# Four 512-column products per step, into an unused PSUM bank, in the loop of an attention recurrence

## The edit

A helper issues products of a 128x128 block of `toep` with its first 512 columns into PSUM bank 6, which nothing reads. Two are issued in each step ahead of the wait for `d_rdy`, and two behind the last location product of the step. The sum of the softmax moves from bank 6 into a free column of bank 1.

```diff
-        SW, EB, AT, SE = bank[1][:, 0:B], bank[3], bank[4], bank[6][0:B, 0:1]
+        SW, EB, AT, SE = bank[1][:, 0:B], bank[3], bank[4], bank[1][0:B, B:B + 1]
...
+            def keep_busy(n):
+                for _ in range(n):
+                    t.matmul(bank[6][:, :], toep[:, 0:P], toep[:, 0:512], start=True, stop=True)
...
                             t.matmul(GT[:, q, 2, :], ws3[:, k, (q + 1) * P:(q + 2) * P], sst[:, :], start=False, stop=(q == 1 and k == 2))
 
+                    keep_busy(2)
                     t.wait_ge(s["d_rdy"], l + 1)
...
                     locations(range(U1, U2)).then_inc(s["loc_b"], 1)
+                    keep_busy(2)
```

## The program it belongs to

```python
def step(carry, tgt):
    s, c, alpha = carry
    f = lax.conv_general_dilated(alpha, conv_w, (1,), 'SAME', ...)
    e = jnp.einsum('a,bta->bt', va, jnp.tanh(enc_proj + (s @ Wa_s.T)[:, None, :]
                                           + jnp.einsum('bft,af->bta', f, Wa_f) + ba))
    e = jnp.where(mask, e, jnp.float32(-1e+30))
    alpha_new = jax.nn.softmax(e, axis=1)[:, None, :]
    g = jnp.einsum('bt,btd->bd', alpha_new[:, 0], hbatch)
    y = jnp.tanh(g @ L_gy_w.T + L_gy_b + s @ L_sy.T) @ L_yy_w.T + L_yy_b
    rec = tgt @ L_ys.T + s @ L_ss.T + g @ L_gs_w.T + L_gs_b
    ig, fg, cg, og = jnp.split(rec, 4, axis=1)
    c_next = _sig(fg) * c + _sig(ig) * jnp.tanh(cg)
    s_next = _sig(og) * jnp.tanh(c_next)
    return ((s_next, c_next, alpha_new), y)
```

## Baseline

| | before |
|---|---|
| time, median of 3 runs | 1449.51 us (1444.97 to 1455.3) |
| profiled execution: its time, its span | 1448.91 us, 1447.1 us |
| TensorE matmul busy, share of the span | 1109.5 us, 77% |
| VectorE, ScalarE busy | 647.7 us, 372.7 us |
| one step of the loop (L1081 at 303.26 to L1081 at 311.79 us) | 8.53 us |
| granted TensorE clock, mean of the execution | 0.75 |

### Profiler output for the unedited kernel

One profiled execution on the slowest core, in us unless ns is written; L12 is line 12 of the kernel. 1 busy time (PEld: TensorE's weight loads), 2 busy tenths in 40 slices (PEclk: granted clock), 3 DMA queues, 4 the chain that ended last, 5 costly groups with the idle time before them and its releaser, 6 DMA issues.

```text
span 1447.1 us, 37047 instructions
## 1 busy us (share of the span) xinstructions
PE 1109.5 (77%) x14135; PEld 734.9 (51%) x14135; DVE 647.7 (45%) x2253; ACT 372.7 (26%) x1198; POOL 223.8 (15%) x423
## 2 busy tenths in 40 slices
PE   3877777777777777878799999993177778988880
PEld 2566666667666666633344445441033334446560
DVE  5554455555554555347322222223668756422223
ACT  2222222222222222110122222220077710013330
POOL 0000000000000000004111111114622201012214
PEclk7755555555555555579999999997589979999995
DMA  7000000000000000111499999994400030139986
GB/s 204 6 0 0 0 0 0 0 0 0 0 0 0 0 0 0 44 59 44 167 338 357 354 367 361 336 367 135 132 1 0 0 145 23 36 110 332 321 286 191
DMA packets 63857, 170.67 MB, mean 118 GB/s; under 512 B 7957, under 2 KB 24213, under 8 KB 57174
## 3 DMA queue, kind: packets, MB, share of 16 engines
q1 hardware_dynamic: 53750, 137.30, 26.4%
q0 software_dynamic: 10080, 33.04, 7.9%
HBM read 143.54 MB, written 26.77 MB: 118 GB/s over the span
## 4 chain that ended last, share of the span: by engine, by line
PE 51%; DVE 23%; DMA 8%; ACT 7%; issue 6%; POOL 4%; SPq 2%; DVEq 0%; POOLq 0%; ACTq 0%
PE bank L1219 12%; PE bank L1088 6%; PE bank L1233 6%; DMA region<-in_w 5%; PE bank L1159 4%; PE bank L1109 4%; DVE encloc L487 3%; PE bank L1176 3%; DVE pact L508 3%; POOL hidT L840 3%; PE bank L1099 2%; PE bank L1065 2%; ACT prob L913 2%; ACT pact L981 2%; PE bank L1212 1%
## 5 line engine op out<-in xcount | busy, mean ns | idle before, releaser
L1219 PE MATMUL bank<-region,work 128*128 128x512 f32 (+1 forms) x624 | 234.1, 519 | 19.7 <-DMA region<-in_w 18.5
L1219 PEld LDWEIGHTS bank<-region,work 128*128 128x128 f32 x624 | 114.3, 193 | 99.1 <-issue 82.9
L694 DVE SCALAR_TENSOR_TENSOR ga<-gth,bank 128x256 f32<-128x256 f32 (+1 forms) x78 | 28.7, 368 | 255.7 <-ACT gth L951 255.7
L1088 PE MATMUL bank<-va,th 128*16 128x2 f32 x4096 | 133.7, 167 | 9.6 <-ACT th L911 0.2
L1088 PEld LDWEIGHTS bank<-va,th 128*16 128x16 f32 x4096 | 122.6, 103 | 30.9 <-ACT th L911 30.9
L1065 PE MATMUL bank<-al,region 128*128 128x16 f16 x2072 | 123.0, 175 | 19.9 <-DVE al L534 19.0
L833 POOL DMA_INDIRECT work<-hid_d,tli x78 | 74.3, 953 | 381.5 <-PE bank L1212 348.9
L1065 PEld LDWEIGHTS bank<-al,region 128*128 128x128 f16 x2072 | 108.2, 104 | 29.1 <-DVE al L534 27.4
L1233 PE MATMUL bank<-region,zT 128*128 128x512 f32 x250 | 121.0, 596 | 0.9 <-DVE zT L701 0.9
L1067 PE MATMUL bank<-al,region 128*128 128x16 f16 x2072 | 114.0, 174 | 0.0
L911 ACT ACTIVATE th<-pact 128x80 f32<-128x80 f32 (+2 forms) x320 | 79.0, 284 | 126.6 <-DVE pact L508 117.5
(11 more groups left out here) (223 smaller groups left out, 1677.0 us busy)
## 6 DMA issues: line engine op xcount, KB each, us to landing
region<-in_w SPq DMA_DIRECT2D x47, 1024.0 KB, 6.8
region<-in_w SPq DMA_DIRECT2D x78, 512.0 KB, 7.9
y_d<-work SPq DMA_DIRECT2D x78, 256.0 KB, 5.4
region<-in_w SPq DMA_DIRECT2D x31, 256.0 KB, 6.2
hid_d<-hid SPq DMA_DIRECT2D x16, 256.0 KB, 3.8
region<-in_s SPq DMA_DIRECT2D x3, 1024.0 KB, 4.9
xres<-in_x SPq DMA_DIRECT2D x8, 256.0 KB, 4.4
region<-comb_d SPq DMA_DIRECT2D x2, 1024.0 KB, 10.3
```

The source lines that it names most:

```text
L1088: ins = t.matmul(EB[0:B, 2 * u:2 * u + 2], th[:, u * B:(u + 1) * B], va2[:, :], start=False, stop=(u == NU - 1))
L1219: ins = t.matmul(bank[2 + b.par][:, 0:2 * I], xgT[b.par][:, c, :], wbuf1[b.slot][:, c, 0:2 * I], start=(c == 0), stop=(c == HC - 1))
```

## Expected

A dependent chain through four engines bounds each step, TensorE only at its short products. Gains of 0.3 us a step, 19 us in all, and 2 or 3 behind the loop gave about 1428; falling clock: 1434 us, range 1422 to 1470.

## Timing with the edit

Slower: a run takes 1.7% more time than it did.

The changed kernel takes 1473.49 us (median of 4 runs, 1468.62 to 1478.82), the kernel before 1448.13 us in the same comparison: ratio of the means 1.0169, 95% interval 1.0116 to 1.0222. By the medians it is slower by 25 us. The profiled executions differ by 23.4 us (1472.28 against 1448.91).

What follows compares the result with a forecast made beforehand.

Steps and rivals of the forecast that it cites:

- that the clock rises: In the 64-step loop, four wide products a step lift TensorE from 1.2 GHz; falling between bursts may give part back.
- What a higher clock would have been worth: Gain in the chain's products L1081, L1088, L1099 and L1109: 0.3 us a step, 19 us over 64 steps.
- The other side: Clock stays 1.2 GHz; products ahead of L1099 delay each step about 0.3 us: 1468 us; slower by over 1%: 0.27.
- The wide product itself: One added product of 512 columns takes at most 0.50 us at 1.2 GHz, put at 0.43, half at 2.4 GHz.
- The wait for the new state: TensorE's 1.13 us wait behind the location products: two added products, 0.43 us at the risen clock, fit into it.

## Review

### Why the prediction was wrong

**The main cause.** The clock did not rise, and the two products ahead of the probabilities' product held it back by about 0.36 us in every step. With the pair ahead of that product alone the kernel took 1474.2 us, the changed kernel 1473.49; with the pair behind the location products alone it took 1450.94, the kernel before 1450.56. All of the loss is in the pair ahead.

**The step that failed: that the clock rises.** The forecast of 1434 us rested on four wide products a step bringing TensorE from 1.2 to 2.4 GHz. The granted clock in the loop was 0.50 before and after. TensorE's records were busy 76% of the loop before, 92% after, and 95% with one product ahead and three behind, at the same 0.50. The forecast had the contrary evidence at hand, the stretch behind the loop in which TensorE was busy 4.00 of 4.00 us at 0.50, and gave it too little weight: a full row of the engine did not mean a high clock here. What would have raised it is open: four of these products a step left it at 0.50, 48 a step brought it to a mean of 0.85, and nothing between was run.

**What a higher clock would have been worth: right within its size.** The forecast put 0.3 us a step. With 24 products in either place the clock rose to a mean of 0.85 in the loop. Behind those bursts it was 1.00, and the chain's products gained 0.27 us a step (0.12 of it in the probabilities' product), about 17.3 us of 1449. So even a clock that had risen at no cost would have brought 1.2% in the loop. Most of the products in the chain are narrow, and they gain little: the three products of 16 columns with the state took 0.22 us in place of 0.25. The Trainium skill, page "TensorE: Matmul & The Clock Gate", section "Wait — 56ns, not 53.3ns?", says that the distance from one product to the next never drops below about 25 ns however few the columns. The trace agrees: the location products of 16 columns start 25 ns apart at 2.4 GHz, and about 26.5 ns apart at 1.2 GHz.

**The other side: the mechanism was right, the size too small.** The forecast named it: at 1.2 GHz two products take 0.85 us in a wait of 0.45 and delay the step by about 0.3 us, to 1468 us. The size was off in the sum itself: 0.85 - 0.45 is 0.40 us, some 26 us over 64 steps and about 1475 us, and no reason was given for putting 0.3. Measured, the probabilities' product starts 0.41 us after its input is done, where it started 0.05 us after it, and the step grew from 8.53 to 8.90 us. That is 0.37 us and 23.7 us in all, in place of 19; the time fell outside the range, which ended at 1470. The wide product itself was sized well: in a row each further one takes 0.43 us. The Trainium skill, page "TensorE: Matmul & The Clock Gate", section "Back-to-back issue gap", gives the gap at the low clock as the number of columns divided by 1.2 GHz, by which 512 columns would take an estimated 427 ns; the trace agrees with its 0.43 us.

Both terms look different when they are counted from the start of one product to the start of the next, as the ends in the profile are modelled. The waiting product started 0.95 us after the first of the pair (310.56 against 309.61 us), not 0.85; why 0.1 us more passes there is not shown. The room for the pair was 0.59 us, not 0.45: before, the probabilities' product started 0.78 us after the group of six products ahead of it (307.63 against 306.85 us), and the pair starts 0.19 us after that group (309.61 against 309.42 us). The difference, 0.95 - 0.59 = 0.36 us, is the delay.

**The wait for the new state: right.** Two products fitted into it with 0.26 us left, and even three did: with one ahead and three behind the kernel took 1449.45 us, ratio 0.9987 (0.997 to 1.0005), and its step was 8.53 us. The three took 1.27 us from the first one's start to the state product's start (302.82 to 304.09 us). The idle row of 1.13 us shows less room than there was: before, 1.30 us passed from the start of the last location product to that of the state product (310.49 to 311.79 us), and the next product can start some 0.03 us after the former. The moved accumulator cost nothing either, as it is in that kernel too.

### What to carry to other kernels

Work put into an engine's wait is free only if it ends before the wait would; size it at the clock that the trace shows there now, not at the clock that it is meant to bring, and from the starts of the products: here the pair took 0.95 us where 0.59 was free, while three products took 1.27 us where 1.27 was free, at no cost. Before trying to raise a clock, ask what the chain's own products would gain at it: here 0.27 us of 8.53. Filler stood best here in the longest idle row, behind the location products; even there it cost nothing but brought nothing.

### What was not expected of the hardware

TensorE's busy share and its granted clock went apart: 189.43 of 200 us busy at 0.50 with four of the wide products a step, and 387.69 of 400 us at a mean of 0.85 with 48. What the clock did was set by more than how full the engine's row is; by what, no run here shows. With 24 products in either place it also did not stay up through a step. It was 1.00 in the narrow products from 539.83 to 543.00 us, 0.50 from 544.30 to 547.30 us, inside a burst in which TensorE was busy all the time, and 1.00 again from 550.25 to 552.07 us. Of two bursts of 24 in one step one took 7.03 us and the next 5.34, and the difference of 1.69 us is that of about 8 products at 0.43 in place of 0.22 us.
